# The score table of a graph-attention unit, on POOL instead of VectorE

## What was changed

POOL makes the table at the head of its quarter, ahead of the step columns of the value weights and of the split. It waits for `acT` and for the edge scores that read this table's buffer last. VectorE no longer makes it.

```diff
+            def score_table(v_, n):
+                pool.wait_ge(s_at, n + 1)
+                need(pool, s_s, UG * (n - 1))
+                pool.sem_inc(s_turn, 1)
+                g.tensor_tensor(tab[v_ % 2][:, :, :], blk, acT[v_ % 2][:, 1, :].unsqueeze(1).to_broadcast([SR, TYPES, N]),
+                                ALU.mult).then_inc(s_tab, 1)
+
...
             def quarter(u, p, t, i):
                 ve, pf, _ = behind(u, p, t, CTX)
+                if running(i, SCORE):
+                    score_table((u - SCORE) % UNITS, i - SCORE)
                 if entering(i) and not ahead(p, t):
                     step_weights(u, p, t, i, entry(p, t))
...
-            def score_table(v_, n):
-                dve.wait_ge(s_at, n + 1)
-                v.tensor_tensor(tab[v_ % 2][:, :, :], blk, acT[v_ % 2][:, 1, :].unsqueeze(1).to_broadcast([SR, TYPES, N]),
-                                ALU.mult).then_inc(s_tab, 1)
-
...
                     if running(i, SOFT):
                         leaky(vf, i - SOFT)
-                    if running(i, SCORE):
-                        score_table(vs, i - SCORE)
                     edge_masks(u, p, (0, 1))
                 else:
-                    if running(i, SCORE):
-                        score_table(vs, i - SCORE)
                     route_part(u, p, t, 0)
```

More of the change, by code:

```diff
@@ L1209, in quarter @@
             def quarter(u, p, t, i):
-                vs, _, _ = behind(u, p, t, SCORE)
                 vf, _, _ = behind(u, p, t, SOFT)
```

## The computation

```python
for t in range(T_ITER):                       # 4 steps, 32 graphs of 128 nodes, 128 features
    xc = x_ctx * var_drop
    pl, pc = _lin(x_loc, w_pl, b_pl), _lin(xc, w_pc, b_pc)
    x_joint = jnp.concatenate([x_loc, xc, pl * pc], axis=-1)
    q = _lin(x_joint, w_q, b_q)
    k = _lin(x_joint, w_k, b_k) * _lin(cmd, w_pk, b_pk)[:, None, :]
    v = _lin(x_joint, w_v, b_v) * _lin(cmd, w_pv, b_pv)[:, None, :]
    for i in 1..4:                            # four edge types
        s = (q @ w1[i])[:, :, None] + (k @ w2[i])[:, None, :]
        edge_score = edge_score + jnp.where(adj == i, s, 0.0)
    e = jnp.where(edge_score > 0, edge_score, ALPHA * edge_score)
    prob = jax.nn.softmax(jnp.where(adj > 0, e, -9e15), axis=-1)
    x_ctx = _lin(jnp.concatenate([xc, prob @ v], axis=-1), w_mu, b_mu)
y = _lin(jnp.concatenate([x_loc, x_ctx], axis=-1), w_cb, b_cb)
out = x + top2_of_8_expert_ffn(y)             # 4096 tokens, 128 -> 512 -> 128
```

## Where the time went without the edit

| | |
|---|---|
| time, median of 3 runs (lowest to highest) | 515.75 us (514.79 to 517.6) |
| the profiled execution's own time | 512.49 us |
| its span | 510.6 us |
| busy share of the span: PE, VectorE (DVE), ScalarE (ACT), POOL | 89%, 71%, 60%, 46% |
| chain that ended last: PE, DVE, POOL | 74%, 10%, 3% |
| table instructions (DVE line 1169) | 64, median 406 ns |
| PE / DVE / POOL busy in the 30 us from 120 us on | 29.36 / 27.01 / 8.54 us |
| the same from 270 us on | 29.36 / 27.15 / 22.44 us |
| the same from 30 us on (first steps) | 22.91 / 25.08 / 9.50 us |

### One profiled run, no edit

The page is one execution under the profiler, slowest core; times in us unless marked ns, Lnnn a source line. Parts: engine busy times, 40 slices in busy tenths (PEclk is TensorE's granted clock), DMA queues, the critical chain, the costliest instruction groups (busy, mean ns, idle before and its releaser), DMA issues.

```text
span 510.6 us, 12835 instructions
## 1 busy us (share of the span) xinstructions
PE 452.5 (89%) x3172; PEld 383.0 (75%) x3204; DVE 362.1 (71%) x1072; ACT 308.7 (60%) x1120; POOL 232.8 (46%) x554
## 2 busy tenths in 40 slices
PE   4768799999999988999999998969999999999950
PEld 4446677777777776777777776659999999999950
DVE  4888999999987999999999986353444333335535
ACT  1135576776766666666666766646666666766633
POOL 0733322222222333222477776007777777776540
PEclk9999999999999999999999999989999999999995
DMA  7950000002111110000121010223443333552227
GB/s 258 342 192 1 3 0 1 0 0 60 46 32 31 43 43 2 1 2 1 37 49 38 31 34 27 57 60 101 134 128 92 91 91 100 181 158 61 66 62 246
DMA packets 36450, 37.05 MB, mean 73 GB/s; under 512 B 5519, under 2 KB 32309, under 8 KB 36000
## 3 DMA queue, kind: packets, MB, share of 16 engines
q1 hardware_dynamic: 31232, 22.97, 16.0%
q0 software_dynamic: 4864, 9.12, 5.3%
q10 hardware_dynamic: 288, 4.19, 2.1%
HBM read 25.74 MB, written 12.62 MB: 75 GB/s over the span
## 4 chain that ended last, share of the span: by engine, by line
PE 74%; DVE 10%; issue 6%; DMA 3%; POOL 3%; ACT 3%; DVEq 0%; ACTq 0%; SPq 0%; POOLq 0%; another core or an unknown queue 0%
PE ps L487 68%; PE ps L574 2%; PE ps L608 2%; DVE sc L1174 1%; PE ps L556 1%; POOL loc L858 1%; ACT w1s L725 1%; DMA expert_rows<-eqn,wx 1%; DVE wx L969 1%; DVE vac L1192 1%; DMA w1s<-expert_rows 1%; DMA wx<-expert_inputs 1%; ACT pay L725 1%; DMA fs<-fsT 1%; PE ps L557 1%
## 5 line engine op out<-in xcount | busy, mean ns | idle before, releaser
L725 ACT ACTIVATE eqn<-ps,b1s 128x128 f32<-128x128 f32 x312 | 89.1, 368 | 52.5 <-PE ps L487 52.4
L1174 DVE TENSOR_REDUCE sc<-ps 128x128 f32<-128x512 f32 x128 | 87.1, 680 | 9.5 <-PE ps L487 3.7
L487 PE MATMUL ps<-xt,eqn 128*128 128x128 f32 x624 | 85.1, 280 | 6.1 <-DVE eqn L1200 5.9
L875 POOL DMA_INDIRECT expert_inputs<-pay,posi x64 | 65.2, 1019 | 49.9 <-DVE posi L1061 26.7
L487 PE MATMUL ps<-w2s,eqn 128*128 x624 | 84.2, 278 | 0.9 <-ACT eqn L725 0.7
L487 PEld LDWEIGHTS ps<-xt,eqn 128*128 128x128 f32 x624 | 76.0, 192 | 7.3 <-issue 6.9
L487 PEld LDWEIGHTS ps<-w2s,eqn 128*128 128x128 f32 x624 | 76.6, 193 | 2.2 <-issue 1.7
L888 POOL CAST parts<-vac 128x16 bf16<-128x16 f32 x64 | 12.5, 196 | 129.8 <-DVE vac L1192 129.8
L487 PE MATMUL ps<-wx,xc 128*128 128x136 f32 x256 | 52.3, 286 | 16.1 <-POOL wx L859 12.8
L725 ACT ACTIVATE pr<-pr,nm 128x128 f32<-128x128 f32 x128 | 50.3, 394 | 21.6 <-DVE nm L1184 21.6
L925 POOL DMA_INDIRECT expert_rows<-eqn,wx x54 | 53.0, 981 | 19.5 <-issue 10.9
(11 more groups left out here) (156 smaller groups left out, 875.3 us busy)
## 6 DMA issues: line engine op xcount, KB each, us to landing
wx<-expert_inputs SPq DMA_DIRECT2D x54, 64.5 KB, 1.9
xs<-xT SPq DMA_DIRECT2D x16, 128.0 KB, 3.2
mk<-mask SPq DMA_DIRECT2D x16, 128.0 KB, 3.7
ad<-adj SPq DMA_DIRECT2D x16, 128.0 KB, 3.2
w1s<-w ACTq DMA_DIRECT2D x1, 2048.0 KB, 10.4
w2s<-w ACTq DMA_DIRECT2D x1, 2048.0 KB, 15.7
pay<-expert_rows SPq DMA_DIRECT2D x4, 512.0 KB, 5.4
w1s<-expert_rows SPq DMA_DIRECT2D x4, 512.0 KB, 4.8
```

The costliest lines, as they stand in the source:

```text
L487: return nc.tensor.matmul(o, l, r, start=start, stop=stop, **k)
L725: return nc.scalar.activation(o, i, f, **k)
L875: g.indirect_dma_start(xe_d, bass.IndirectOffsetOnAxis(ap=posi[:, h * HT + t, k:k + 1], axis=0), pay[:, k, t, :], None, bounds_check=2 * R ...
L1174: v.tensor_reduce(sc[v_ % 2][:, b, :], ps_s[b][:, :].rearrange("p (r j) -> p j r", r=TYPES), AX.X, ALU.max).then_inc(s_sm, 1)
```

## A guess before measuring

The prediction took a closed loop through TensorE's value product, VectorE's value rows, POOL's split and the next transposes as the bound. Its sum, 32 x 1.0 + 16 x 1.0 - 16 x 0.2 = +45 us, gave 561 us, range 538 to 582.

## On the chip

The kernel now needs 15.7% more time.

| | before | after |
|---|---|---|
| time, median (lowest to highest) | 515.27 us (513.52 to 517.6) | 596.27 us (593.96 to 597.97) |
| span of the profiled execution | 510.6 us | 592.1 us |
| table: engine, median of one | VectorE, 406 ns | POOL, 1146 ns |

The ratio is 1.1572, 95% interval 1.1527 to 1.1616: slower by 81 us. These are lines of the page of the kernel after: busy time and share by engine, the chain that ended last by engine, and two of the costliest groups (count, busy us, mean ns, then the idle time of the engine ahead of them).

A forecast was written before the change was run, and what follows sets the result against it.

The forecast's parts named there:

- Direction and path: Loop of value product, value rows, split and next transposes: late weights delay each value product by the table's duration; slower, 0.95.
- steady term: In 32 quarters that neither enter a group's first step nor dispatch, value weights wait behind POOL's table: 1.0 us more each.
- dispatching term: In the 16 quarters that dispatch, POOL has no pause, so the table lengthens its round by about 1.0 us each.
- entry term: In 16 entry quarters VectorE has the most work; losing its 0.41 us table may give back half, 0.2 us each.

## Looking back

### Why the prediction was right about the path and wrong about the entry quarters and the size

**The main cause.** Forecast were 45 us more, 561 us; the kernel became 81 us slower, 596.3 us. The change put POOL's table ahead of POOL's two small copies that complete the value weights, and these copies end the wait of TensorE's value product. With the same table on the same engine, but the copies ahead of it, the kernel took 544.4 us in place of 596.3: 52 of the 81 us are the order of these instructions. Another 21 us are the 16 quarters in which POOL also dispatches rows and has no time left: with VectorE making the table again in these quarters, the time fell further to 523.5 us. When VectorE made the table that is read and POOL an unread one beside it, these quarters still took 84.5 us, against 68.9 before the change. The last 10 us belong to the other 48 quarters, the ones with a table on POOL, above all to the 32 steady ones (8.2 us). They fit the trace, where VectorE's leaky step is slowed from 409 to 1289 ns beside that table; no run took this slowing away by itself.

**Direction and path: held.** It was forecast that the loop of value product, value rows, split and transposes has no slack, and that each steady quarter grows by the table's duration, since the weights come behind it. From the second transpose of the key scores to the value product it was 1.13 us before and 2.50 after (143.80 to 146.30 us), and the rest of the loop changed by 0.10 us. These are the two rows before:

```profile
141.04 0.22 PE L557 MATMUL ps<-bfc,parts 128*128 128x128 bf16 x1
...
142.17 0.40 PE L487 MATMUL ps<-wx,xc 128*128 128x136 f32 x2
```

**The steady term, 32 x 1.0 us: the right mechanism, too small.** It measured 46.1 us, 1.44 per quarter. The table took 1.15 us and not 1.0; POOL started it 0.20 us after ScalarE's rows, where 0.1 was assumed; and the copies took 0.52 us from the first start to the second end, where 0.4 was assumed, as the first of them now takes 0.38 us in place of 0.19, beside a stretched VectorE step. The Trainium skill (GPSIMD Engine Reference, section 3.1) says about 2.6 cycles an element for two inputs, from which 1.2 us had been estimated; the 1146 ns of the trace agree, and that estimate was nearer than the 1.0 that the sum used.

**The dispatching term, 16 x 1.0 us: nearly right.** It measured 19.0 us, 1.19 per quarter, about the table's duration. POOL without a pause ahead of its split was enough to read it from.

**The entry term, -16 x 0.2 us: this step failed, and in its sign.** It said that VectorE has the most work in the 16 quarters of the groups' first steps, so that taking 0.41 us off it gives back half, and it charged the table nothing there. These quarters cost 14.0 us instead. Before the change, too, their value product waited for POOL's copies, 1.65 us in this one:

```profile
53.51 0.18 DVE L1164 TENSOR_TENSOR locC<-ps,bcst 128x32 f32<-128x32 f32 x1
...
53.85 1.30 POOL L858 COPY loc<-locC 128x8 f32<-128x8 f32 x1 [1.83 <-issue]
...
54.28 0.41 DVE L1169 TENSOR_TENSOR tab<-bfc,acT 64x512 bf16<-64x512 bf16 x1
...
55.46 0.47 PE L487 MATMUL ps<-wx,xc 128*128 128x136 f32 x2 [1.65 <-POOL wx L859]
```

VectorE does stand in this path: POOL's first copy reads `locC` and starts 0.16 us after VectorE has written it. But VectorE's table comes behind that row in its order, so taking it away does not bring the row forward within its quarter, while POOL's table, put ahead of the copies, delays them as in the steady quarters. With the copies ahead of POOL's table these quarters were back within 1.0 us of the kernel before, slightly above it, although VectorE made no table. Its relief brought nothing on balance; what it would bring without POOL's table beside it no run shows.

**What was left out.** Without its 64 tables of 0.41 us VectorE would be busy for 26 us less. Its busy time rose instead, from 362.1 to 391.5 us, since some of its operations stretch while POOL's table runs, most of all those with two SBUF inputs. That it matters shows with the copies ahead of the table: VectorE is then busy for 97.99 of 102 us, and a steady quarter still takes 4.37 us in place of 4.05.

The miss, in parts of the two profiled spans: they differ by 81.5 us, the sum was 44.8 us, and of the 36.7 us between, 14 come from the steady term, 17 from the entry term, 3 from the dispatching quarters and 2 from the rest.

### What to carry to other kernels

Before moving an instruction to an idle engine, look at what stands behind it in that engine's order and who waits for that: a busy share of 46% says nothing about a small copy that must not be late. If the move is wanted anyway, the work with the nearest reader goes first; here that was two lines and 52 us. Count the receiving engine's time stage by stage, and expect the operations of the engine that was relieved to stretch while the moved instruction runs beside them.

### What the runs showed of the hardware

With the copies ahead of the table, VectorE's leaky step, 409 ns before, took 1.37 us when it began 0.07 us after POOL's table of 1.15 us: it ended 0.29 us after the table did, as though it had stood still until then. Where both engines made a table, VectorE's ended 0.28 us after POOL's. The reduction with its input in PSUM kept its 0.68 us. The Trainium skill (SBUF — State Buffer, sections "Who interferes with whom" and "Summary: rules for kernel authors") says that a VectorE instruction with two SBUF inputs and a GpSimd instruction that reads SBUF contend for one read interface, and that in this lock the later one blocks fully; the trace agrees in these durations, though no run here looked at the port itself. A step with one SBUF input stretched too: two of VectorE's mask steps, 0.48 us together elsewhere, took 1.45 us from 47.84 us of the kernel after, beside a POOL table that ran from 47.73 to 48.93 us.

It works the other way as well: a POOL copy of 8 elements, 0.19 us in a steady quarter, took 1.30 us in an entry quarter of the kernel before (from 53.85 us on), where VectorE ran three operations with two SBUF inputs and its mask steps one after another until 55.10 us. With the copies ahead of POOL's table, and so with no table on VectorE in between, the same copy took 0.96 us.

TensorE's granted clock was 0.71 of full speed from 23 to 45 us of the kernel after, between its two levels of 1.2 and 2.4 GHz, where the kernel before had 0.92 in the same stretch. A value product at 26.82 us took 0.79 us there, and 0.47 us in the entry quarter at 55.84 us. So a part of the first entry quarters' 7.5 us is clock. That the change lowered it is not shown. With the copies ahead of the table the clock was 0.92 in this stretch, and 0.69 in the run that also gave VectorE its table back in the last quarters, although these two kernels run the same instructions up to those quarters. The engine was busy for 14.34 of the 22 us in the kernel after and for 14.67 before; why the clock differs stays open.

```profile
23.00:45.00 22.00, 14.34 (x59) 9.93 (x60) 15.31 (x43) 4.87 (x16) 8.15 (x24) 0.71 0.43 168
```

```profile
23.00:45.00 22.00, 17.38 (x77) 13.12 (x78) 18.60 (x54) 6.01 (x20) 9.92 (x28) 0.69 0.38 147
```

The first is the row of the kernel after, the second that of the run with 0.69: the stretch and its length, the busy us of PE, PEld, DVE, ACT and POOL with their counts, the granted clock, the DMA share and GB/s.
